# Ternary weights without a stage of their own: tiles and products as slots of the attention

## The edit

The stage is gone. Tile 0 is made while x is normalized. Each later tile is loaded in two pieces, summed in one slot, compared in four steps of 1024 columns in four slots after it, and turned by one transposing transfer into the only buffer for turned tiles; nothing is stored and loaded again. All 64 F are main jobs, eight per head. The query weights have one buffer instead of two and are loaded in four pieces over two slots; cosine and sine come in pieces of 512 positions, one for each rotation of a query block; Wo is loaded in pieces during the attention and the output stage. The attention's rows of heads 0 to 6 are loaded back during the last head, by ScalarE's queue; those of head 7 after it. The copy of an F result stands at the head of VectorE's slot.

```diff
 def main_job(s):
     h, qt, g, j = unit(s)
-    if j < 2 and (g == 0 or h < H - 1):
-        return ("Q", h, 3, j) if g == 0 else ("Q", h + 1, g - 1, j)
-    if h < H - 1:
-        if g >= 1 and j >= 2:
-            k = 6 * h + 2 * (g - 1) + j - 2
-            return ("F", EARLY + k // 4, k % 4)
-    elif 4 <= qt <= 9:
-        k = 6 * h + qt - 4
-        return ("F", EARLY + k // 4, k % 4)
-    return None
+    if qt < 2:
+        return ("Q", h, 3, qt)
+    if h == H - 1:
+        k = qt - 2 if qt < 6 else qt - 3 if 7 <= qt < 11 else None
+    elif g == 0:
+        k = j - 2
+    elif j < 2:
+        k = 2 * g + j
+    else:
+        return ("Q", h + 1, g - 1, j - 2)
+    return None if k is None else ("F", 2 * h + k // 4, k % 4)
+def tern_step(s):
+    h, qt, _, _ = unit(s)
+    if 1 <= qt <= 5:
+        return 2 * h + 1, qt - 2          # -1: the row sum; 0 to 3: the steps
+    if 8 <= qt <= 12 and h < H - 1:
+        return 2 * h + 2, qt - 9
+def tern_load(s):
+    return {6: (2 * h + 2, 0), 7: (2 * h + 2, 1), 13: (2 * h + 3, 0), 14: (2 * h + 3, 1)}.get(qt)
+def tern_turn(s):
+    return 2 * h + 1 if qt == 6 else 2 * h + 2 if qt == 14 and h < H - 1 else None
...
 SyncE
+            def turn_tern(o):
+                sp.wait_ge(v_q, 5 * o + 5)
+                if o >= 1:
+                    sp.wait_ge(p_job, JOB[("F", o - 1, 3)] + 1)
+                sp.dma_start(out=qf[:].rearrange("p (c n) -> p c n", n=128), in_=tern[:],
+                             transpose=True).then_inc(d_qf, 16)
...
 TensorE
-            for o in range(NT):
-                pe.wait_ge(v_q, 3 * o + 3)
-                for half in range(2):
-                    turn(("w", o, half), tern[o % 2], half * 1024, 8)
-                if o >= 1:
-                    f_part(F_LIST[o - 1], 0, NCH)
-            f_part(F_LIST[NT - 1], 0, NCH)
...
 VectorE
+            def ternary(o, k):
+                v0 = 5 * o
+                lo = slice((k // 2) * 1024, (k // 2) * 1024 + 1024)
+                if k == 0:
+                    ve.wait_ge(a_abs, o + 1)
+                    ve.tensor_scalar(thr[:, 1:2], thr[:, 0:1], 0.7 / C, None, ALU.mult).then_inc(v_q, 1)
+                ve.wait_ge(v_q, v0 + k + 1)
+                if k % 2 == 0:
+                    ve.tensor_scalar(ltn[:], wf[:, lo], -1.0, thr[:, 1:2], ALU.mult, ALU.is_gt).then_inc(v_q, 1)
+                else:
+                    ve.scalar_tensor_tensor(tern[:, lo], wf[:, lo], thr[:, 1:2], ltn[:], ALU.is_gt, ALU.subtract
+                                            ).then_inc(v_q, 1)
...
             for s in range(NSLOT):
+                if s >= 1 and main_job(s - 1) and main_job(s - 1)[0] == "F":
+                    f_copy(main_job(s - 1))
...
-                if s >= 1 and main_job(s - 1) and main_job(s - 1)[0] == "F":
-                    f_copy(main_job(s - 1))
...
                 if rope_at(s):
                     rope(("q",) + rope_at(s))
+                if tern_step(s) and tern_step(s)[1] >= 0:
+                    ternary(*tern_step(s))
...
 ScalarE
+            def row_sum(o):
+                ac.wait_ge(d_wf, 32 * (o + 1))
+                if o >= 1:
+                    ac.wait_ge(d_qf, 16 * o)
+                ac.activation(tern[:], wf[:], AF.Abs, accum_out=thr[:, 0:1]).then_inc(a_abs, 1)
...
+                if tern_step(s) and tern_step(s)[1] < 0:
+                    row_sum(tern_step(s)[0])
+                if s >= NU - 8 and s < NU - 1:
+                    k = s - NU + 8
+                    ac.wait_ge(p_job, JOB[("F", NT - 1, k // 2)] + 1)
+                    for half in range(2):
+                        ac.wait_ge(d_ao[half], 16 * 4 * (k + 1))
+                    ac.dma_start(out=aoT[:, 2 * k * T:(2 * k + 2) * T].rearrange("p (c t) -> p c t", c=2),
+                                 in_=ao_dram[2 * k:2 * k + 2].rearrange("c p t -> p c t")).then_inc(d_aoT[k], 16)
```

More of the change, by code:

```diff
@@ L89 @@
                 _job(("K", _tt // 4 - 1, _m), "a")
-for _tb in range(4):
-    _job(("KP", _tb), "a")
 for _tb in range(3):
@@ L94 @@
         _job(("Q", 0, _tb, _half), "a")
+    if _tb == 0:
+        for _k in range(4):
+            _job(("KP", _k), "a")
 _job(("CM",), "v")
@@ L97 @@
     _job(("QP", 0, _tb), "v")
-for _k in range(4 * EARLY):
-    _job(("F", _k // 4, _k % 4), "v")
 N_A = len(JOBS)
@@ L137, in rope_at, with end_job @@
     h, qt, g, j = unit(s)
[L138 to L142, removed]
-    return None
+    if qt == 2:
+        return (h, 3)
+    if j == 0 and g >= 2 and h < H - 1:
+        return (h + 1, g - 2)
+    if qt == 0 and h >= 1:
+        return (h, 2)
+    return None
+def end_job(s):
+    pair = rope_at(s - 1) if s >= 1 else None
+    return ("QP",) + pair if pair else None
+def tern_step(s):
+    if s >= NU:
+        return None
+    h, qt, _, _ = unit(s)
[3 more added lines that the diff above has]
+        return 2 * h + 2, qt - 9
+    return None
+def tern_load(s):
+    if s >= NU or unit(s)[0] == H - 1:
+        return None
+    h, qt, _, _ = unit(s)
+    return {6: (2 * h + 2, 0), 7: (2 * h + 2, 1), 13: (2 * h + 3, 0), 14: (2 * h + 3, 1)}.get(qt)
+def tern_turn(s):
+    if s >= NU:
+        return None
+    h, qt, _, _ = unit(s)
+    return 2 * h + 1 if qt == 6 else 2 * h + 2 if qt == 14 and h < H - 1 else None
 def weigh_parts(s):
@@ L185 @@
     TURNS += [(("x", _tt, 0), "a"), (("x", _tt, 1), "v")]
-for _o in range(NT):
-    TURNS += [(("w", _o, 0), "a"), (("w", _o, 1), "a")]
 TURN = {key: n for n, (key, _) in enumerate(TURNS)}
@@ L199 @@
         ROPES.append(("q",) + rope_at(_s))
-R_A = len([key for key in ROPES if key[0] == "k" or key[1:] in ((0, 0), (0, 1), (0, 2))])
+R_A = 11
+CS_LAST = [2 * tb + 1 for tb in range(4)] + list(range(8, len(ROPES)))
+CS_TB = [tb for tb in range(4)] + [key[2] for key in ROPES[8:]]
+CS_OF = [r // 2 if r < 8 else r - 4 for r in range(len(ROPES))]
 ROPE = {key: r for r, key in enumerate(ROPES)}
@@ L270, in build_program @@
         vt = new("vt", NT * 512, BF16)
-        wq = [new(f"wq{k}", NCH * 256, BF16) for k in range(2)]
+        wq = new("wq", NCH * 256, BF16)
+        wf = new("wf", C, F32)
         qT = new("qT", 2 * T, BF16)
-        qf = [new(f"qf{k}", C, BF16) for k in range(2)]
-        cosT = new("cosT_sb", T, BF16)
-        sinT = new("sinT_sb", T, BF16)
+        qf = new("qf", C, BF16)
+        cs = [new(f"cs{k}", 1024, BF16) for k in range(2)]
         raw0 = new("raw0", 1024, BF16)
@@ L284, in build_program @@
         gd = [new(f"gd{k}", 128, F32) for k in range(2)]
-        qst0 = over("qst0", C, BF16, "ptb")
-        raw = [raw0, over("raw1", 1024, BF16, "ptb", 4096)]
+        tern = new("tern", C, BF16)
+        ltn = new("ltn", 1024, BF16)
         ident = new("ident_sb", 128, BF16)
@@ L295, in build_program @@
         st = [new(f"st{k}", 8, F32) for k in range(2)]
-        thr = [new(f"thr{k}", 2, F32) for k in range(2)]
+        thr = new("thr", 2, F32)
         qp = new("qp", H * NT, F32)
@@ L306, in build_program @@
         wk = over("wk", NCH * 512, BF16, "es0")
-        xt = [over("xt0", C, F32, "qT"), over("xt1", C, F32, "qf0"), over("xt2", C, F32, "kpb0")]
+        xt = [over("xt0", C, F32, "qT"), over("xt1", C, F32, "ptb"), over("xt2", C, F32, "kpb0")]
         xn = [over("xn0", C, BF16, "eg1"), over("xn1", C, BF16, "xy0")]
[L310 to L314, removed]
+        raw = [raw0, over("raw1", 1024, BF16, "ptb", 8192)]
         kprow = over("kprow", T, BF16, "kpb1")
@@ L319, in build_program, with kcol @@
         aoT = over("aoT", 2 * H * T, BF16, "xnT")
-        wo = [over("wo0", NCH * 512, BF16, "wq0"), over("wo1", NCH * 512, BF16, "kT"),
-              over("wo2", NCH * 512, BF16, "vt"), over("wo3", NCH * 512, BF16, "pt")]
+        wo = [[over("wo0a", 4096, BF16, "wq"), over("wo0b", 4096, BF16, "wf")],
+              [over("wo1a", 4096, BF16, "kT", 8192), over("wo1b", 4096, BF16, "vt")],
+              [over("wo2a", 4096, BF16, "kT"), over("wo2b", 4096, BF16, "vt", 8192)],
+              [over("wo3a", 4096, BF16, "pt"), over("wo3b", 4096, BF16, "pt", 8192)]]
         NYB = 10
         yb = [over(f"yb{k}", 512, F32, "es0", 2048 * k) for k in range(NYB)]
+        def kcol(kv, half, lo):
+            return ((1 - kv) * 2 + half) * T + lo
         ps_s = ec(nc.psum_tensor("ps_s", [128, 2048], F32))
@@ L340, in build_program @@
         d_wk = sem("d_wk")
-        d_wq = [sem(f"d_wq{k}") for k in range(2)]
-        d_wf = [sem(f"d_wf{k}") for k in range(2)]
+        d_wq = sem("d_wq")
+        d_wf = sem("d_wf")
+        d_cs = [sem(f"d_cs{k}") for k in range(2)]
         d_kp = sem("d_kp")
-        d_qst = [sem(f"d_qst{k}") for k in range(2)]
         d_kpb = [sem(f"d_kpb{k}") for k in range(2)]
-        d_qf = [sem(f"d_qf{k}") for k in range(2)]
+        d_qf = sem("d_qf")
         d_x = [sem(f"d_x{k}") for k in range(3)]
@@ L393, in _, with load_cs @@
             for dst, src in ((ident, "ident"), (dirs, "dirs"), (maskS, "maskS"), (maskG, "maskG"),
```

(161 more changed lines are left out.)

74 lines of the change are left out of this document (23 added, 51 removed).

## The program it belongs to

```
xn = layernorm(x)                              # x: (8, 2048, 2048)
q, k = rope(xn @ Wq), rope(xn @ Wk)            # 8 query heads, 2 key/value heads, width 256
v = xn @ Wv
a = softmax(causal(q @ k.T / 16)) @ v
b = softmax(causal(qp * kp)) @ v               # qp, kp: q[..., :3], k[..., :3] times a direction per head
attn = ((1 - hs) * a + hs * b) @ Wo            # hs: one scale per head
thr = 0.7 * mean(abs(W), axis=-1)              # W: (2048, 2048), a row per output
t = where(W > thr, 1, where(W < -thr, -1, 0))  # ternary weights
out = x + attn + (xn @ t.T + bias)
```

## The kernel as it stood

| | before |
|---|---|
| median of 3 runs | 1353.55 us (1329.92 to 1401.2) |
| profiled execution | 1321.43 us |
| its span, slowest core | 1319.9 us |
| TensorE busy | 1109.4 us, 84% |
| VectorE busy | 750.5 us, 57% |
| ScalarE busy | 554.5 us, 42% |
| main lines of the chain that ended last | matmuls of Q and F into three groups of banks 11%, 9%, 4%; Wo 7% |

### Its profile

How to read it: one execution, slowest core, us unless ns; L and a number is a source line. 1 busy time by engine, 2 the same in 40 slices (tenths; PEclk the granted TensorE clock), 3 DMA queues, 4 the chain that set the end, 5 groups by cost and what they waited for, 6 DMA issues and landing times.

```text
span 1319.9 us, 18973 instructions; the slowest of 8 cores (1303.5 to 1319.9 us)
## 1 busy us (share of the span) xinstructions
PE 1109.4 (84%) x5672; PEld 526.7 (40%) x5672; DVE 750.5 (57%) x1653; ACT 554.5 (42%) x1014; POOL 158.2 (12%) x265
## 2 busy tenths in 40 slices
PE   0778978666779999998999999999987587599997
PEld 0434433333334444444444444444443233244443
DVE  2645436555558778687787887878867502111121
ACT  1432413444447566566675665756656300000000
POOL 2000000011210200111102111000111031011111
PEclk9989989888889999999999999999998798799999
DMA  9932103678796867968868666555695699966653
GB/s 207 239 101 96 64 1 113 191 232 245 233 116 118 148 117 128 123 146 131 128 130 138 137 136 117 134 113 122 141 161 109 119 262 193 258 154 156 161 145 97
DMA packets 217347, 193.32 MB, mean 146 GB/s; under 512 B 151320, under 2 KB 180120, under 8 KB 213152
## 3 DMA queue, kind: packets, MB, share of 16 engines
q1 hardware_dynamic: 172608, 122.86, 42.9%
q0 software_dynamic: 44640, 69.26, 25.2%
HBM read 129.12 MB, written 48.27 MB: 134 GB/s over the span
## 4 chain that ended last, share of the span: by engine, by line
PE 53%; DMA 17%; DVE 13%; issue 12%; ACT 3%; SPq 1%; DVEq 1%; POOL 0%; ACTq 0%; another core or an unknown queue 0%; POOLq 0%
PE ps_j L607 11%; PE ps_t L607 9%; PE ps_s L739 7%; PE ps_s L607 4%; PE ps_s L698 4%; DMA wf<-WF 3%; PE ps_s L699 3%; PE ps_j L739 3%; PE ps_t L739 3%; DMA OUTT<-yb 3%; DMA yb<-y_dram 2%; PE ps_s L593 2%; PE ps_t L716 2%; DMA ptb<-es 2%; DVE nmx L937 2%
## 5 line engine op out<-in xcount | busy, mean ns | idle before, releaser
L937 DVE TENSOR_REDUCE nmx<-ps_s 128x1 f32<-128x128 f32 (+15 forms) x128 | 164.9, 1288 | 83.3 <-PE ps_s L701 83.0
L1081 ACT ACTIVATE es<-ps_s,nmx 128x128 bf16<-128x128 f32 (+15 forms) x128 | 148.9, 1163 | 129.6 <-DVE nmx L937 88.1
L1069 ACT ACTIVATE eg<-kpb,nmg,qp 128x128 bf16<-128x128 bf16 (+14 forms) x120 | 148.8, 1240 | 110.1 <-DVE es L957 109.1
L698 PE MATMUL ps_s<-kT,qT 128*128 128x512 bf16 (+2 forms) x320 | 114.4, 358 | 32.5 <-ACT es L1081 31.2
L739 PE MATMUL ps_s<-aoT,wo 128*128 128x512 bf16 x512 | 119.8, 392 | 26.0 <-DVE yb L966 20.2
L607 PE MATMUL ps_j<-xnT,wq 128*128 128x512 bf16 x480 | 111.2, 386 | 5.5 <-DMA wq<-WQ 5.5
L699 PE MATMUL ps_s<-kT,qT 128*128 128x512 bf16 (+2 forms) x320 | 111.0, 359 | 0.0
L607 PE MATMUL ps_t<-xnT,wq 128*128 128x512 bf16 x480 | 108.5, 379 | 0.0
L966 DVE TENSOR_TENSOR yb<-ps_s,yb 128x512 f32<-128x512 f32 x32 | 20.3, 685 | 153.7 <-PE ps_s L739 78.4
L607 PE MATMUL ps_j<-xnT,qf 128*128 128x512 bf16 x448 | 105.5, 390 | 0.0
L957 DVE TENSOR_TENSOR es<-es,eg 128x128 bf16<-128x128 bf16 (+15 forms) x128 | 92.8, 725 | 14.4 <-DVE es L955 1.4
(11 more groups left out here) (129 smaller groups left out, 1628.9 us busy)
## 6 DMA issues: line engine op xcount, KB each, us to landing
xt<-X SPq DMA_DIRECT2D x16, 1024.0 KB, 9.7
wf<-WF SPq DMA_DIRECT2D x16, 1024.0 KB, 8.5
xy<-XT SPq DMA_DIRECT2D x64, 256.0 KB, 4.4
y_dram<-xy POOLq DMA_DIRECT2D x64, 256.0 KB, 3.8
yb<-y_dram SPq DMA_DIRECT2D x64, 256.0 KB, 5.7
OUTT<-yb POOLq DMA_DIRECT2D x64, 256.0 KB, 5.3
wq<-WQ POOLq DMA_DIRECT2D x32, 256.0 KB, 11.3
ao_dram<-ao POOLq DMA_DIRECT2D x64, 128.0 KB, 4.0
```

The lines of the kernel that those rows point to most:

```text
L698: pe.matmul(o, q0, kT[:, k0:k0 + w], start=True, stop=False)
L937: ve.reduce_max(nmx[s % 2][:], ps_s[:, b0:b0 + (s % NT + 1) * 128], AX.X, negate=True).then_inc(v_mx, 1)
L1069: ac.activation(e[:, 0:kl - 128], kpb[h % 2][:, 0:kl - 128], AF.Exp, bias=nmg[:, s:s + 1], scale=qp[:, s:s + 1], accum_out=sm[:, 2:3])
L1081: ac.activation(es[s % 3][:, 0:kl], ps_s[:, b0:b0 + kl], AF.Exp, bias=nmx[s % 2][:], accum_out=sm[:, 0:1]).then_inc(a_es, 1)
```

## Forecast, written ahead of the run

Transfers and VectorE were taken to bound the removed stage, TensorE the attention (189.14 of 200 us busy). 145 - 50 - 20 + 12 = 87 us less, from 1329.92 to 1243 us, range 1205 to 1295.

## On the chip

Change in run time: -3.7%.

The changed kernel took 1289.86 us (median of 4 runs, 1274.43 to 1305.35). The kernel before, run beside it, took 1341.74 us (median of 4). The ratio is 0.963 with a 95% interval of 0.954 to 0.972, so some 49 us less. Executions in which the clock of one die had dropped (of the changed kernel those of 1300.86 and 1305.35 us) are left out of the ratio.

A forecast was written before the change was run, and what follows sets the result against it.

The forecast's parts named there:

- 145 (the stage): Before the attention: removing the ternary-weight stage, from 230.98 us to a late query weight's landing at 376.37, saves 145 us.
- 50 (products moved out of it): Beside the attention: 16 still-needed products cost nearly their own 3.45 us each on TensorE, 55 us, taken as 50.
- 20 (VectorE's steps and transfers beside the attention): Beside the attention: later-turned probabilities and VectorE's steps in each unit's path cost 20 us; VectorE stays below TensorE.
- 12 (an earlier end): At the kernel's end: loading the attention's rows earlier gives back 12 us.
- probabilities that are turned later: Beside the attention: added transfers delay the turns of probabilities; charged 20 us together with VectorE's steps.
- its strongest way to a slower end: Beside the attention: transfers limit, 128 units each wait about 1 us more, tiles stall products; ends near 1345 us.

## Afterwards

### Why the prediction had the direction right and the saving too large

The prediction said 1243 us, 87 us less than before, as 145 (the stage) - 50 (products moved out of it) - 20 (VectorE's steps and transfers beside the attention) + 12 (an earlier end). 1289.86 us were measured, by the ratio about 49 us less, inside the range but near its upper end. By the traces the same sum is 128 - 41 - 63 + 25: every term was off, the third by far the most.

**The main cause of the outcome.** Removing the stage brings the attention's first row maximum 128 us earlier (358.6 to 230.6 us, mean of the cores), and the output stage is 25 us shorter; the attention grows by 104 us and takes most of that back. 128 + 25 - 104 = 49. Of the 104 us, 82 are seven heads at about 11.8 us and 22 the last head. Two runs took parts of this away. With the last head's products one slot later and its row loads behind the last unit, the ratio to the kernel before went from 0.963 to 0.952. With the added ternary steps and the weights' loads cut to a sixteenth and the product's copy moved behind the maximum, it went to 0.934. These delays are shown by runs.

**The stage, taken as 145 us, was 128.** The prediction followed the chain of waits from the first threshold to the landing of a late query weight at 376.37 us. But in the kernel before the first unit of the attention had its maximum at about 358 us: the last 18 us of that chain already ran beside the first, small units. A stage ends where the next stage's first instruction starts, not where the chain leaves the last line that one has in mind.

**The moved products, taken as 50 us, cost 41 at most, and not for the reason given.** The prediction charged each product its own time on TensorE. The first half of each head (slots 0 to 7), where two products were added, grew by 5.9 us, 41 in seven heads, and shows TensorE busy without a gap, as that price said. Of the 5.9, slots 2 and 3, which took the products, hold 4.9, and slot 0, into which a rotation was moved, 1.2. Yet with 14 of the 16 matmuls of each of those two products left out, this half became only 0.9 us shorter: in slots 2 and 3 VectorE's rotation, ternary steps and copies need nearly as long. A busy engine without a gap isn't proof that less work on it saves time; a second limit stood right behind it.

**VectorE's steps and the transfers, taken as 20 us, cost about 63.** This is the term that was mis-sized. The prediction set VectorE's added 67 us against its free time in the average and added a small charge for steps in the path of a unit. In slots 8 to 15 of a head the scores take three or four of their four banks, so the next scores wait for the exponential of the unit before, and a late maximum or exponential reaches TensorE. Three additions delay them there: ternary steps of 0.75 and 1.28 us, the product's copy of 0.74 us now ahead of the maximum, and a row sum for which ScalarE waited up to 4.2 us (core 0). Taken away singly, they gave 2.1, 1.0 and 2.4 us of this second half; together 6.4, and the half was 47.2 us, as long as before (47.7). A common limit that these edits left in place (the turns, the products, the moved rotations) would have kept it long. Times seven heads the second half cost 41 us. Not all of it was waiting: with the three delays gone, TensorE idled 3.7 us less in each second half and was busy 2.8 us less with the same matmuls, because in the changed kernel 5.9 us of the half ran at 1.2 GHz and then none did.

The other 22 us are the last head. The last tile's products stood one slot behind its turn, not two, and TensorE stood 5.06 us for it on core 0; with them one slot later that slot fell from 12.4 to 5.3 us. And the rows loaded back at that time held up the turns of the probabilities, one of which took 20.67 us from issue to landing against a median of 4.3 in the kernel before; with the rows loaded later the two slots there fell from 23.2 to 11.2 us. This is what the prediction called probabilities that are turned later, and what its strongest way to a slower end feared of every unit (about 1 us each); the traces show it as a cause of lost time in the last head, not in the seven before.

**The end, taken as 12 us from earlier loads of the attention's rows, gave 25, and not from these.** With all rows loaded behind the last unit again, the stretch from the last maximum to the end was 254.8 us, as after the change (254.4; before 279.3). By exclusion it is the loads of Wo, which the kernel before issues as 12 transfers at once, landing in a median of 39.8 us while the first sums wait behind them and TensorE stands 19.0 us for banks; no run put these loads back.

**Turns, loads and the clock.** The Trainium skill, page "DMA: Bandwidth & Descriptors", section "Issuing engines are not separate DMA queues", says that transfers issued by different engines share the same DMA engines. The 20.67 us agree: the row loads went out on ScalarE's queue, the turns on SyncE's. The clock followed the gaps: after 3.04 us of idle time a 128x512 matmul of the scores took 0.63 us instead of 0.38, and the granted clock of that half was 0.94, a mean of stretches at 2.4 and at 1.2 GHz. The Trainium skill, page "TensorE: Matmul & The Clock Gate", Part 1, has an idle TensorE fall back to half rate; the rows agree.

**What stays open.** How much of the shorter loads' gain is the late row sum and how much lighter traffic was not separated: the run with the three edits also takes 14 MB of loads out of the attention. No run left out both the products' matmuls and VectorE's steps in the first half, and the Wo loads were not put back.

### What to carry to other kernels

Work moved beside a pipelined loop isn't priced by the free share of an engine but by the slot it falls into: look in each slot for the hand-over that the busiest engine waits for (here maximum, exponential, next scores). Placing additions where a spare bank or a spare slot absorbs them would follow from this; of that, only the later slot for the last tile's products was tried. A gap at such a hand-over can cost more than its length: here the matmuls behind it ran at half the clock. A load must be ahead of its first reader by more than it takes to land, and a burst of large loads must not meet transfers that the loop waits for; loading early is worth nothing where the late load was not waited for. When one engine is full, check how far behind it the next one is before its work is called the price.

### What the runs showed that was not expected

Three small delays in one hand-over (0.7 to 1.3 us of VectorE's work each, and a row sum that came late) cost 6.4 us of each second half, more than any of them gave back alone (2.4 us at most), and nearly half of that was TensorE's clock and not its waiting: 2.8 us of busy time for the same matmuls. And 7 MB of row loads taken out of the last head and put behind it cost nothing at the end (254.8 against 254.4 us), while the two slots that they had met in the head gave back 12 us.
